# Reordering recurrence steps, exponentials and a value projection in an attention and feed-forward kernel

## The diff under test

On ScalarE the raw copy and the late high parts of a turn's start go ahead of the scaling of unit 3, and in the fourth group the exponentials go ahead of the reciprocals of unit 7, with `sum_reciprocal` of group 3 ahead of the scaling of unit 8. On VectorE the division of unit 1 and its successor's first backward scan move from the start of a turn into the end of the turn before (for the first turn, behind the rounding of weights); `normalise` of group 3 goes ahead of unit 8's backward scans, whose `add_own` goes between the residual additions. On TensorE the value projection of tile 0 is cut in two, with the transposes of the maxima between the halves.

```diff
--- before.py
+++ after.py
@@ -526,12 +526,12 @@
                 load_k(b, 2)
                 reciprocals(b, 2)
                 own_exp(b, 3)
-                weigh(b, 3, 0)
                 copy_raw(b, 2)
                 late_high_parts(b)
+                weigh(b, 3, 0)
+                weigh(b, 3, 1)
                 copy_maxima(b, 0)
                 copy_values(b, (0,))
-                weigh(b, 3, 1)
 
                 exps(b, 0, 0, 5)
                 cap_exp(b, 4)
@@ -578,19 +578,19 @@
                 own_exp(b, 7)
                 weigh(b, 7, 0)
                 copy_maxima(b, 3)
+                weigh(b, 7, 1)
+
+                exps(b, 3, 0, 2)
                 sum_reciprocal(b, 2)
-
-                weigh(b, 7, 1)
-                exps(b, 3, 0, 5)
+                exps(b, 3, 2, 6)
                 cap_exp(b, 8)
-                exps(b, 3, 5, 9)
+                exps(b, 3, 6, 12)
                 load_k(b, 7)
                 reciprocals(b, 7)
                 own_exp(b, 8)
-                exps(b, 3, 9, 12)
+                sum_reciprocal(b, 3)
                 weigh(b, 8, 0)
                 weigh(b, 8, 1)
-                sum_reciprocal(b, 3)
                 cap_exp(b, 9)
                 load_k(b, 8)
                 reciprocals(b, 8)
@@ -943,6 +943,8 @@
                     cap(-1, 10 + k // 2)
                 round_weights(ch, first + k, first, rounded(first + c))
             wq_done.append(ch.n)
+            finish(-1, 9)
+            backward(-1, 10, 0)
 
             def maxima(b, g, k):
                 n = (b * GROUPS + g) * SLOTS + k
@@ -995,19 +997,17 @@
 
             def turn(b, more):
                 maxima(b, 0, 0)
-                finish(b, 1)
                 maxima(b, 0, 1)
-                backward(b, 2, 0)
+                backward(b, 2, 1)
+                add_own(b, 2)
                 maxima(b, 0, 2)
-                backward(b, 2, 1)
                 maxima(b, 0, 3)
-                add_own(b, 2)
+                forward(b, 3, 0)
+                forward(b, 3, 1)
                 maxima(b, 0, 4)
-                forward(b, 3, 0)
                 maxima(b, 0, 5)
                 split_maxima(b, 0)
 
-                forward(b, 3, 1)
                 finish(b, 2)
                 late_lows(b)
                 cap(b, 4)
@@ -1073,10 +1073,9 @@
                 forward(b, 8, 1)
                 finish(b, 7)
                 cap(b, 9)
+                normalise(b, 3)
                 backward(b, 8, 0)
                 backward(b, 8, 1)
-                add_own(b, 8)
-                normalise(b, 3)
 
                 qc = Chain(dve, quant, QUANT_STEPS, b)
 
@@ -1093,12 +1092,14 @@
                 for j in range(CJ):
                     dve.wait_ge(proj_ready, b * CJ + j + 1)
                     nc.vector.tensor_tensor(xt[:, j, :], bank[j][:, :], xt[:, j, :], ALU.add).then_inc(x2_ready, 1)
-                    if j < 2:
-                        forward(b, 9, j)
+                    if j == 0:
+                        add_own(b, 8)
+                    elif j == 1:
+                        forward(b, 9, 0)
+                        forward(b, 9, 1)
+                        cap(b, 10)
                     else:
                         join(j - 2)
-                    if j == 1:
-                        cap(b, 10)
                 join(CJ - 2)
                 join(CJ - 1)
                 act_scales(qc, BLOCK // CJ)
@@ -1130,6 +1131,8 @@
                 for c in ROUNDING:
                     round_acts(qc, inter[:, 4 * c:4 * c + 4, :], inter_q[c]).then_inc(iq_ready, 1)
                 assert qc.n == QUANT_STEPS, qc.n
+                finish(b, 9)
+                backward(b, 10, 0)
                 for j in range(CJ):
                     dve.wait_ge(down_ready, b + 2)
                     nc.vector.tensor_tensor(xt[:, j, :], bank[j][:, :], xt[:, j, :], ALU.add).then_inc(out_ready, 1)
@@ -1139,16 +1142,18 @@
 
         @block.tensor
         def _(pe):
-            def project_values(b, t):
-
-                if t >= 2:
-                    pe.wait_ge(h_ready, b * CJ + CJ)
-                else:
-                    pe.wait_ge(raw_copied, 2 * b + 2)
-                for j in range(CJ):
+            def project_values(b, t, first=0, last=CJ):
+
+                if first == 0:
+                    if t >= 2:
+                        pe.wait_ge(h_ready, b * CJ + CJ)
+                    else:
+                        pe.wait_ge(raw_copied, 2 * b + 2)
+                for j in range(first, last):
                     mm = nc.tensor.matmul(value_bank(t)[:, :], h[:, j, P * t:P * t + P], wqkv[:, j, 2 * C:3 * C],
-                                          start=(j == 0), stop=(j == CJ - 1))
-                mm.then_inc(v_ready, 1)
+                                          start=(j == 0), stop=(j == CJ - 1), skip_group_check=True)
+                if last == CJ:
+                    mm.then_inc(v_ready, 1)
 
             def project_qk(b, g, s):
 
@@ -1256,8 +1261,9 @@
                 project_qk(b, 2, 1)
                 scores(b, 0, 4)
                 scores(b, 0, 5)
-                project_values(b, 0)
+                project_values(b, 0, 0, 2)
                 transpose_maxima(b, 0)
+                project_values(b, 0, 2)
                 for g in range(GROUPS):
                     nxt = g + 1 < GROUPS
                     for n in range(UNITS):
```

## The program it belongs to

```python
# _bi_wkv(r, k, v, w, u, time_emb), called with k = v = fside
decay = exp(-exp(w)) * (0.5 + 0.5 * tf)
ek = exp(min(k, 30)); ekv = ek * v
a = a * decay + ekv_t; b = b * decay + ek_t      # scans: nf, df forward, nb, db in reverse
euk = exp(min(u + k, 30))
num = nf + nb - ekv + euk * v; den = df + db - ek + euk
out = sigmoid(r) * (num / max(den, 1e-8)) * (0.8 + 0.2 * tf)

x = x + attention(wkv(x, fside, fside, w1, u1, cond), w_qkv, w_o)   # causal softmax(q k / sqrt(32)) v, then w_o
x = x + ffn(wkv(x, fside, fside, w2, u2, cond), w_gate, w_up, w_down)  # w_down(silu(gate) * up), rounded operands
```

## Baseline

| | |
|---|---|
| median of 3 runs | 964.92 us (960.77 to 965.91) |
| span of the profiled execution | 959.9 us; the lowest of the three times is 960.77 us |
| PE busy | 765.0 us, 80% |
| DVE busy | 766.4 us, 80% |
| ACT busy | 468.7 us, 49% |
| chain that ended last | PE 44%, DVE 36%, issue 10%, ACT 5%, DMA 3% |

### Its profile

The page is one execution under the profiler, slowest core; times in us unless marked ns, Lnnn a source line. Parts: engine busy times, 40 slices in busy tenths (PEclk is TensorE's granted clock), DMA queues, the critical chain, the costliest instruction groups (busy, mean ns, idle before and its releaser), DMA issues.

```text
span 959.9 us, 10348 instructions
## 1 busy us (share of the span) xinstructions
PE 765.0 (80%) x3793; PEld 372.6 (39%) x3793; DVE 766.4 (80%) x1057; ACT 468.7 (49%) x694; POOL 73.8 (8%) x149
## 2 busy tenths in 40 slices
PE   2656527789779999897889998878899989996756
PEld 1222213245444444354434444544344445652322
DVE  2999999789996878989978798899787886525466
ACT  4755644438664362386643623766445334442230
POOL 1000000111100002111000021110000211100000
PEclk9777758889998999999989999999899999998788
DMA  8622210445400003654000036540000273300001
GB/s 318 243 75 80 96 53 12 98 99 149 105 21 14 1 12 88 186 143 110 12 23 1 11 85 189 144 110 12 23 1 11 59 205 88 88 1 0 1 0 44
DMA packets 30306, 72.25 MB, mean 75 GB/s; under 512 B 5808, under 2 KB 5808, under 8 KB 28464
## 3 DMA queue, kind: packets, MB, share of 16 engines
q1 hardware_dynamic: 19792, 46.94, 16.6%
q0 software_dynamic: 6144, 16.79, 7.4%
q10 hardware_dynamic: 4320, 7.87, 2.5%
HBM read 33.82 MB, written 4.19 MB: 40 GB/s over the span
## 4 chain that ended last, share of the span: by engine, by line
PE 44%; DVE 36%; issue 10%; ACT 5%; DMA 3%; POOL 1%; SPq 1%; DVEq 0%; ACTq 0%
PE bank L1302 12%; PE bank L1156 6%; PE bank L1314 5%; PE bank L1242 4%; PE bank L1231 4%; PE bank L1149 4%; DVE negmax L961 3%; PE bank L1213 3%; DVE num L861 2%; DMA stacks<-rows 2%; DVE fn L847 2%; PE bank L1182 2%; PE bank L1215 2%; DVE den L861 1%; DVE ekv L843 1%
## 5 line engine op out<-in xcount | busy, mean ns | idle before, releaser
L961 DVE TENSOR_REDUCE negmax<-bank 128x4 f32<-128x512 f32 (+2 forms) x96 | 99.2, 1034 | 43.3 <-PE bank L1189 25.5
L1213 PE MATMUL bank<-stacks 128*128 128x512 f32 (+3 forms) x256 | 104.9, 416 | 34.9 <-ACT region L504 31.9
L300 POOL DMA_DIRECT2D stacks<-rows x128 | 69.7, 552 | 756.3 <-DVE region L746 363.8
L504 ACT ACTIVATE region<-bank 128x384 f32<-128x384 f32 (+1 forms) x192 | 95.8, 522 | 57.2 <-PE bank L1216 54.8
L1156 PE MATMUL bank<-h,wqkv 128*128 128x512 f32 x256 | 116.3, 606 | 7.0 <-DVE region L1113 4.2
L1182 PE MATMUL bank<-stacks 128*128 128x128 f32 (+3 forms) x256 | 77.9, 398 | 10.1 <-DMA stacks<-rows 4.6
L1215 PE MATMUL bank<-maxrow,pick 128*128 128x512 bf16 (+3 forms) x256 | 82.3, 321 | 0.0
L1149 PE MATMUL bank<-wqkv,h 128*128 128x512 f32 x128 | 65.1, 661 | 16.0 <-ACT rows L491 16.0
L1302 PE MATMUL bank<-region,gate_q 128*128 128x512 bf16 x256 | 62.2, 387 | 16.8 <-DVE region L746 16.8
L1213 PEld LDWEIGHTS bank<-stacks 128*128 128x128 f32 x256 | 50.8, 199 | 62.7 <-ACT region L504 50.6
L1156 PEld LDWEIGHTS bank<-h,wqkv 128*128 128x128 f32 x256 | 48.8, 194 | 66.0 <-issue 56.3
(11 more groups left out here) (158 smaller groups left out, 1379.0 us busy)
## 6 DMA issues: line engine op xcount, KB each, us to landing
stacks<-rows SPq DMA_DIRECT2D x128, 128.0 KB, 4.0
stacks<-rows POOLq DMA_DIRECT2D x128, 128.0 KB, 4.6
kt<-in_fside ACTq DMA_DIRECT2D x30, 256.0 KB, 3.2
h<-in_x SPq DMA_DIRECT2D x4, 1024.0 KB, 5.6
region<-in_w_gate SPq DMA_DIRECT2D x4, 1024.0 KB, 12.0
xt<-in_x SPq DMA_DIRECT2D x4, 1024.0 KB, 7.8
region<-in_w_up SPq DMA_DIRECT2D x4, 1024.0 KB, 5.8
region<-in_w_down SPq DMA_DIRECT2D x4, 1024.0 KB, 4.8
```

The costliest lines, as they stand in the source:

```text
L300: eng.dma_start(stacks[HD * r:HD * r + HD, at:at + 2, i, :].bitcast(F32), rows[mine, q:k + 1:k - q, :]).then_inc(stacked[s][i], 16)
L504: nc.scalar.activation(probs[:, i, P_AT[tiles[0]]:P_AT[tiles[0]] + columns], bank[4 + n % 2][:, 0:columns], ACT.Exp, scale=SCALE).then_inc ...
L961: nc.vector.tensor_reduce(o, scored, AX_X, ALU.max, negate=True).then_inc(max_taken, 1)
L1213: nc.tensor.matmul(o, ks[s][:, i, P * t:P * t + P], qs[s][:, i, P * t:T], start=True, stop=False, skip_group_check=True)
```

## Timing with the edit

Run time went down by 2.7%.

| | before | after |
|---|---|---|
| median, four runs each | 963.26 us | 937.98 us (936.16 to 939.99) |
| profiled execution: time / span | 960.77 is the lowest of its runs / 959.9 us | 939.99 / 938.3 us |

The ratio is 0.9734, 95% interval 0.9707 to 0.9761: faster by 2.7%, 25.3 us. The two profiled executions are 21.6 us apart in their spans.

A forecast was written before the change was run, and what follows sets the result against it. It took each turn's start to be bound by ScalarE and TensorE, not VectorE's queue. 4 x 5.2 + 3 x 3.8 = 32 us, less a quarter, left 24 us: 941 us, range 930 to 956.

The forecast's parts named there:

- 4 x 5.2 us for the starts: Start of each of four turns: 4.0 us of wait and 1.2 us of overlapped transposing and copying saved.
- 3 x 3.8 us for the ends: End of attention in three turns: 5.2 us offered less 1.4 us taken back; none in the last turn.
- a quarter of 32 us lost: Whole kernel: a quarter lost where VectorE or the stacking transfers set the pace again, leaving 24 us.
- the chain at the start: Start of each turn: chain through ScalarE and TensorE, not VectorE's full queue; TensorE stood 4.00 us for the raw copy.
- the wait of 4.0 us and 1.2 us of transposing and copying that now overlap: Start of a turn: TensorE's wait for the raw copy goes and the cut projection overlaps the transposes, 5.2 us a turn.
- the division and the scan fit VectorE's wait at the end: End of a turn: some 3.1 us of moved VectorE work fits its 3.77 us wait for the down projection.
- this frees 3.1 us where it counts: Start of a turn: VectorE can follow, losing 3.1 us of work with 2.57 us idle ahead of the next group's maxima.
- End of attention, 5.2 us offered: Fourth group: 2.9 us of TensorE's wait plus 2.3 us from value products at 4.51 us instead of 6.78.
- 1.4 us taken back by the recurrence steps behind the division: Fourth division to first join: later backward scans, sums and forward scans cost 1.4 us in each of three turns.

The follow-up runs named there:

- the start's half alone: The changed kernel with its fourth group's end as before, so only the start-of-turn edits remain: 945.99 us, ratio 0.9832 to the kernel before.
- the end's half alone: The changed kernel with the start of a turn as before, so only the end-of-attention edits remain: 950.27 us, ratio 0.9873 to the kernel before.

## Looking back

### Why the prediction was right, and where it was not

The kernel became 25.3 us faster (963.26 to 937.98 us) for two reasons of similar size. First, in the fourth head group ScalarE no longer computes reciprocals ahead of the last exponentials, for which TensorE had stood 2.89 us a turn and then run at a lower clock; with that one order undone the changed kernel took 955.17 us, 17.2 us more, which makes it the largest single cause shown. Second, at the start of a turn the raw copy no longer waits behind the scaling of a scan that VectorE has yet to finish; the start's half alone took 16.1 us off the kernel before, the end's half alone 11.8.

The prediction said 941 us, from 4 x 5.2 us for the starts, 3 x 3.8 us for the ends and a quarter of 32 us lost. Point by point:

- **That the chain at the start goes through ScalarE and TensorE, and not through VectorE's queue: right in the part that the change removed.** The 4.00 us of TensorE's wait for the raw copy became nothing, and the raw copy comes 11.6 us into turns two to four and not 15.9. But the chain of the kernel before had come to that copy through VectorE's queue (7.7 us of it in the third turn, up to the scan for which the scaling waited). The Trainium skill, "PSUM — Partial Sum Buffer", section "Engine vs sequencer instructions", says that the queues of ScalarE and VectorE are strictly first in, first out; the traces agree, as a copy that was ready stood behind a wait for another engine before, and again after.
- **"I count the wait of 4.0 us and 1.2 us of transposing and copying that now overlap: 5.2 us a turn": this step failed.** The maxima were copied only 3.7 to 4.0 us earlier in turns two to four, because the copy had run into a new limit: the late high parts (copies of the third and fourth groups' rows), ahead of it in ScalarE's queue, wait for the transfers that fill the second group's stacks, which land 15.4 to 15.6 us into a turn. With the copy of the maxima put ahead of them it came 6.9 to 7.0 us earlier than before, and the kernel took 929.14 us, 8.8 us below the changed one. The overlap was worth nothing that can be told from noise behind that wait: with the projection whole again the kernel took 939.41 us, 1.4 us more. What the prediction put at nothing was the clock: behind the wait of 4.00 us the projection ran for 5.17 us, and without the wait, in one piece, for 3.65.
- **What became of those 3.7 to 4.0 us: by the first group's division 2.4, 0.6 and 2.2 us were left in turns two, three and four.** Behind the new wait TensorE's clock fell (0.79 over the 8 us from the copy on in each of these turns, 1.00 in the kernel before), and the stretch from the copy to that division grew by 1.3 to 3.3 us; in the third turn the third group's stacks also took 6.87 us to land, and 5.12 before. With the start's half alone the clock stayed at 1.00 in the second turn, which kept all of its 4.1 us, and was 0.57 in the fourth, which kept nothing of its 3.5. So the gains of single turns differ by clock and landing. In the first turn the gain was 5.8 us at the copy and 6.2 at the third division; the clock stayed at 1.00 behind the copy.
- **That the division and the scan fit VectorE's wait at the end, and that this frees 3.1 us where it counts: half right.** They do fit; the 3.77 us of idle time fell to 0.52 and the turn's end did not move. But putting them back among the first maxima cost 1.4 us in all (939.36 us), not 3.1 us a turn, because the wait for the stacks hid them; the clock behind the copy also stayed at 1.00 in that trace, and in the changed kernel's it did not.
- **End of attention, 5.2 us offered: right in mechanism, and a little small.** The stretch between the third and the fourth division shrank by 6.1 to 6.2 us in each of three turns: 2.9 us of wait, 2.3 us of faster value products (6.78 to 4.51 us, granted clock 0.65 to 1.00 over these stretches), 0.6 us of faster scores between the two (2.05 us to 1.48), and 0.4 us that no run isolates. The Trainium skill, "TensorE: Matmul & The Clock Gate", section "Part 1: The HAM clock gate (the "warmup" mystery)", says that the array is held at half its clock until activity releases it. By that, a wait costs twice, and the trace agrees, with 0.50 in the 6 us behind the wait and 1.00 without it.
- **1.4 us taken back by the recurrence steps behind the division: 1.7 us.** What was not foreseen is that the shorter attention lets TensorE stand longer ahead of the gate products, 2.3 us for 0.58 (the trace says 2.52 in the changed kernel, where the first matmul's record is missing). In the first and the third turn the granted clock over the next 8 us was then 0.79 instead of 1.00, and the stretch to VectorE's first product of gates grew by 1.7 us. In the second turn the wait was the same and the clock stayed at 1.00.
- **That the sum came out at 25.3 us against 24 is in part luck, since two errors met.** The starts were taken too large, at 20.8 us where that half alone brings 16.1; the ends were taken at 11.4 us and bring 11.8 alone; and the deduction of a quarter of 32 us, which the prediction worked out from no measured time, covered what the sum had too much. The two halves alone add up to 27.9 us, 2.6 more than together; no run says why.

What stays open: what sets the time in which the stacks land, and so how much of a start's gain is kept, and whether the order of the exponentials alone, with the old order of division, sums and scans behind it, would be faster still.

The rows behind the clock remark, first stretch of gate products in the third turn: before (717 to 725 us), then after (696 to 704 us), with the columns of busy time by engine and the granted clock ahead of the last two.

```profile
717.00:725.00 8.00, 7.89 (x37) 3.64 (x38) 5.07 (x7) 3.17 (x4) 0.00 (x0) 1.00 0.01 2
```

```profile
696.00:704.00 8.00, 7.43 (x27) 3.17 (x29) 4.47 (x6) 1.60 (x2) 0.00 (x0) 0.79 0.01 2
```

### What to carry to other kernels

Where one engine serves two chains, put what the bounding engine waits for ahead of anything that waits for a third one, and then look at the next wait in that same queue: here a copy of 0.57 us stood behind a transfer, and moving it brought another 8 to 9 us, in part by the clock. Before counting a moved step as gain, ask which wait ends last at its new place; work taken out of a queue that then waits for a transfer brought nothing here that could be told from noise. A wait of TensorE of about 3 us was dear for what ran behind it, and shortening one stage opened such a wait in the next.

### What the runs showed of the hardware

- TensorE's clock behind its stops, over all eight traces: each of nine stops of 2.89 to 3.33 us in the fourth head group was followed by a granted clock of 0.62 to 0.81 over the next 9 us. Of eighteen stops of 2.3 us ahead of the gate products, eight were followed by 0.79 to 0.81 over 8 us and ten by 1.00; the six of 0.58 us at that place were all followed by 1.00. The value products of 6.78 us took 4.51 us at full clock.
- A 128 KB copy between rows and stacks took 3.7 to 7.4 us from issue to landing in the third turn's start of the changed kernel (median 5.7). SyncE spent 0.6 to 1.3 us on the issue of each of its eight, so that the last began 6.5 us after the first. Such transfers, of no great size, became the chain of a stretch in which TensorE and VectorE were busy for 98% and 93% of the time.
